# Plain sums of a graph network: packed node-tile numbers, runs of five rows, four staging buffers

### Which function is being tuned?

```python
for i in range(depth):                       # depth = 2
    h_self = x @ W1[i] + b1[i]
    h_nb = x @ W0[i] + b0[i]
    agg = jax.ops.segment_sum(h_nb[edge_src], edge_dst, num_segments=n)
    x = jnp.concatenate([h_self, agg], axis=-1) @ W2[i] + b2[i]
    x = x / jnp.std(x, axis=-1, ddof=1, keepdims=True)
...
messages = x[src] @ W + b
out = jax.ops.segment_sum(messages, dst, num_segments=num_nodes)
```

### What was edited?

`RUN` goes from 4 to 5: a gathered run holds 5 rows, PE does 15 matmuls for each tile of runs in place of 12, and there are 124 groups of four gathers in place of 144 in each plain sum. A row is 296 bf16 values (592 bytes) in place of 320 (640 bytes). Entries of the plan that stand for no run get a row number beyond the end; the gather has a bounds check that leaves those out, where before they read some row. `expand_rows` has four staging buffers in place of two, with its loops unrolled by 4 groups in place of 2, and loads the edge ids into four buffers. Once before the sums, DVE packs pairs of 16-bit node-tile numbers, so that four numbers, of a byte each, stand in 32 bits; PE loads two words for a group in place of eight numbers, and gets each number by a shift and a mask.

```diff
-RUN = 4
+RUN = 5
-ROW_W = 320
+ROW_W = 296
-KEY = ROW_W // 2 - 1
+KEY = DEG // 2 + 1
+NO_ROW = 1 << 20
+STAGES = 4
...
+def load_packed_tiles(nc, g, q):
+
+    words = GROUP // 4
+    _, values = nc.values_load_multi_w_load_instructions(
+        g.tile_row[:].bitcast(I32)[0:1, bass.ds(q * words, words)], engines=[mybir.EngineType.PE],
+        min_val=0, max_val=(NT - 1) * 0x01010101,
+        skip_runtime_bounds_check_because="each byte of a word is a node tile, at most NT - 1")
+    return [nc.s_assert_within((word >> (8 * n)) & 0x7F, 0, NT - 1,
+                               skip_runtime_bounds_check_because="a byte of a word is a node tile, at most NT - 1")
+            for word in values for n in range(4)]
...
 def load_run_plan(nc, g):
...
+            nc.vector.scalar_tensor_tensor(out=g.tile_row[:, 0:TP // 2], in0=wide_row[:, 1:TP:2], scalar=256.0,
+                                           in1=wide_row[:, 0:TP:2], op0=ALU.mult, op1=ALU.add).then_inc(packed, 1)
...
 def expand_rows(nc, g):
...
+            ROUNDS = 2 * STEPS // STAGES
...
-                with act.Fori(0, STEPS) as i:
-                    for r in range(2):
-                        q = i * 2 + r
+                with act.Fori(0, ROUNDS) as i:
+                    for r in range(STAGES):
+                        q = i * STAGES + r
                         act.wait_ge(stored[r], (i + 1) * 16)
                         copy(g.row_build[:, r, :, KEY], g.far_key[:, bass.ds(q * GROUP, GROUP)]).then_inc(keyed, 1)
                         act.wait_ge(expanded, q * 2 + 1)
                         keep_half(copy, 0, r).then_inc(kept0, 1)
                         act.wait_ge(onehot_t_ready, q + 1)
                         act.sem_inc(load_begun, 1)
-                        load_dloc_rows(nc, g, act, 0, q + 2, r, rows_loaded[r])
+                        load_ids(act, q + STAGES, r)
...
-                with pe.Fori(0, STEPS) as i:
-                    for r in range(2):
-                        q = i * 2 + r
-                        node_tiles = load_node_tiles(nc, g, mybir.EngineType.PE, q)
+                with pe.Fori(0, ROUNDS) as i:
+                    for r in range(STAGES):
+                        q = i * STAGES + r
+                        node_tiles = load_packed_tiles(nc, g, q)
                         pe.wait_ge(onehot_t_ready, q + 1)
                         for half, kept in enumerate((kept0, kept1)):
                             pe.wait_ge(kept, q + 1)
                             for k in range(half * HALF, (half + 1) * HALF):
                                 last = nc.tensor.matmul(
-                                    ps_rows[:, k:k + 1, 0:DEG], g.node_onehot_t[:, r, k, :],
+                                    ps_rows[:, k:k + 1, 0:DEG], g.node_onehot_t[:, r % 2, k, :],
                                     g.parts[:, bass.ds(node_tiles[k], 1), :], start=True, stop=True)
...
 def run_sums(nc, g):
...
                                 in_offset=bass.IndirectOffsetOnAxis(ap=g.run_stage[:, r, k:k + 1], axis=0),
+                                bounds_check=ROW_END - 1, oob_is_err=False,
                             ).then_inc(landed[r], 16)
```

More of the change, by code:

```diff
@@ L65 @@
 CHUNK_GROUPS = CHUNK // GROUP
+assert T % (4 * GROUP) == 0
 LAG = 3
@@ L76 @@
 BIG = 1e30
+WHOLE = float(1 << 23)
 LN_EPS = 1e-5
@@ L282, in run_plan_buffers @@
         sb(name, [NT, NT]) for name in ("edges", "runs", "runs_t", "row", "slot_t", "shift_t", "step_t", "zeros"))
-    plan.runs_i, plan.blocks_i = sb("runs_i", [NT, NT], I32), sb("blocks_i", [NT, 1], I32)
-    plan.total, plan.blocks, plan.supers, plan.first, plan.super_first, plan.super_end, plan.beyond = (
-        sb(name, [NT, 1]) for name in ("total", "blocks", "supers", "first", "super_first", "super_end", "beyond"))
+    plan.blocks_i = sb("blocks_i", [NT, 1], I32)
+    plan.total, plan.blocks, plan.supers, plan.first, plan.super_first, plan.super_end, plan.beyond, plan.run_count = (
+        sb(name, [NT, 1]) for name in ("total", "blocks", "supers", "first", "super_first", "super_end", "beyond", "run_count"))
     plan.of_super, plan.super_no, plan.step = (sb(name, [NT, S]) for name in ("of_super", "super_no", "step"))
     plan.reach = sb("reach", [NT, S + GROUP])
-    plan.node_first = sb("node_first", [NT, P])
+    plan.node_first, plan.run_end = sb("node_first", [NT, P]), sb("run_end", [NT, P])
     plan.reached = sb("reached", [NT, 2, GROUP, P])
-    plan.super_base, plan.run_row, plan.run_no = (sb(name, [P, S]) for name in ("super_base", "run_row", "run_no"))
+    plan.super_base, plan.run_row, plan.run_no, plan.no_run = (
+        sb(name, [P, S]) for name in ("super_base", "run_row", "run_no", "no_run"))
     plan.run_row_i = sb("run_row_i", [P, S], I32)
@@ L415, in _, with rounded_up_runs @@
                 done = Chain(dve, run_steps)
+                def rounded_up_runs(to, given):
+                    done(nc.vector.tensor_scalar(out=to, in0=given, scalar1=float(RUN - 1), scalar2=None,
+                                                 op0=ALU.add))
+                    done(nc.vector.tensor_scalar(out=to, in0=to, scalar1=1.0 / RUN, scalar2=0.5 / RUN - 0.5,
+                                                 op0=ALU.mult, op1=ALU.add))
+                    done(nc.vector.tensor_scalar(out=to, in0=to, scalar1=WHOLE, scalar2=None, op0=ALU.add))
+                    done(nc.vector.tensor_scalar(out=to, in0=to, scalar1=-WHOLE, scalar2=None, op0=ALU.add))
                 def rounded_up(to, whole, given, size):
@@ L437, in _ @@
                 rounded_up(plan.blocks[:], plan.blocks_i[:], plan.total[:], P)
-                rounded_up(plan.runs[:], plan.runs_i[:], plan.edges[:], RUN)
+                rounded_up_runs(plan.runs[:], plan.edges[:])
                 dve.sem_inc(run_given, 1)
@@ L446, in _ @@
                 done(nc.vector.tensor_reduce(plan.total[:], plan.runs_t[:], AX, ALU.add))
+                done(nc.vector.tensor_copy(plan.run_count[:], plan.total[:]))
                 rounded_up(plan.supers[:], plan.blocks_i[:], plan.total[:], P)
@@ L469, in _ @@
                                              op0=ALU.mult, op1=ALU.mult))
+                done(nc.vector.tensor_scalar(out=plan.run_end[:], in0=g.ones[0:NT, :],
+                                             scalar1=plan.run_count[:], scalar2=plan.first[:],
+                                             op0=ALU.mult, op1=ALU.add))
                 dve.sem_inc(run_given, 1)
@@ L484, in _ @@
                                              scalar1=1.0 / P, scalar2=None, op0=ALU.mult))
+                dve.sem_inc(run_given, 1)
+                dve.wait_ge(run_product, 6)
+                done(nc.vector.scalar_tensor_tensor(
+                    out=plan.no_run[:].rearrange(halves, h=2), in0=plan.run_no[:].rearrange(halves, h=2),
+                    scalar=1.0 / RUN, in1=b.ps_t[:, :, 0:S // 2], op0=ALU.mult, op1=ALU.subtract))
+                done(nc.vector.tensor_scalar(out=plan.no_run[:], in0=plan.no_run[:], scalar1=-0.5,
+                                             scalar2=float(NO_ROW), op0=ALU.is_ge, op1=ALU.mult))
+                done(nc.vector.tensor_tensor(plan.super_base[:], plan.super_base[:], plan.no_run[:], ALU.add))
+                done(nc.vector.tensor_tensor(plan.run_no[:], plan.run_no[:], plan.no_run[:], ALU.add))
                 dve.sem_inc(run_given, 1)
@@ L506, in _ @@
                 dve.wait_ge(run_starts_used, S // GROUP)
-                done(nc.vector.tensor_scalar(out=plan.run_row_i[:], in0=plan.run_row[:], scalar1=float(ROW_END),
-                                             scalar2=0.0, op0=ALU.min, op1=ALU.max))
+                done(nc.vector.tensor_scalar(out=plan.run_row_i[:], in0=plan.run_row[:], scalar1=0.0,
+                                             scalar2=None, op0=ALU.max))
                 dve.sem_inc(run_given, 1)
@@ L537, in _ @@
                     nc.tensor.transpose(plan.ps_turn[0:NT, 0:NT], square[:], ident).then_inc(run_product, 1)
-                for n, given in enumerate((plan.slot_t, plan.step_t, plan.node_first)):
+                for n, given in enumerate((plan.slot_t, plan.step_t, plan.node_first, plan.run_end)):
                     pe.wait_ge(run_given, n + 3)
                     for h in range(2):
-                        last = nc.tensor.matmul(b.ps_t[0:P if n == 2 else NT, h, 0:S // 2], given[:],
+                        last = nc.tensor.matmul(b.ps_t[0:P if n >= 2 else NT, h, 0:S // 2], given[:],
                                                 plan.of_super[:, h * (S // 2):(h + 1) * (S // 2)],
@@ L544, in _ @@
                     last.then_inc(run_product, 1)
-                pe.wait_ge(run_given, 6)
+                pe.wait_ge(run_given, 7)
                 def find_starts(i, q, r):
@@ L563, in _ @@
             def _(sp):
-                sp.wait_ge(run_given, 6)
+                sp.wait_ge(run_given, 7)
```

(67 more changed lines are left out.)

### Where does the old version spend its time?

How to read it: one execution, slowest core, us unless ns; L and a number is a source line. 1 busy time by engine, 2 the same in 40 slices (tenths; PEclk the granted TensorE clock), 3 DMA queues, 4 the chain that set the end, 5 groups by cost and what they waited for, 6 DMA issues and landing times. The chain is left out here.

```text
span 18810.1 us, 245102 instructions
## 1 busy us (share of the span) xinstructions
PE 8585.6 (46%) x55493; PEld 7174.5 (38%) x55494; DVE 10825.3 (58%) x22624; ACT 1796.8 (10%) x4271; POOL 10268.7 (55%) x10513
## 2 busy tenths in 40 slices
PE   0016203454444444444444465654445544554455
PEld 0005202444433444434444355554225422542255
DVE  8896014555555555545555666666446644664466
ACT  0000000000000000000000111111330133013300
POOL 0777744777737777567777277775007400740064
PEclk9999985555555555555555666666557755775576
DMA  0000013444433444333444333333778577856787
GB/s 7 1 1 2 2 33 84 104 103 105 103 66 104 105 104 105 74 96 104 103 104 102 71 100 99 100 99 74 210 216 259 148 212 215 260 146 189 216 254 184
DMA packets 1641161, 2192.40 MB, mean 117 GB/s; under 512 B 402376, under 2 KB 1130626, under 8 KB 1640584
## 3 DMA queue, kind: packets, MB, share of 16 engines
q0 software_dynamic: 446720, 1015.63, 23.1%
q1 hardware_dynamic: 970140, 765.62, 12.4%
q10 hardware_dynamic: 223920, 407.73, 7.9%
HBM read 1442.46 MB, written 475.96 MB: 102 GB/s over the span
## 5 line engine op out<-in xcount | busy, mean ns | idle before, releaser
L1386 POOL DMA_INDIRECT arena<-gat_table,idx_stage x5280 | 5208.8, 987 | 2380.3 <-issue 1647.7
L2072 POOL DMA_INDIRECT arena<-edge_rows,idx_stage x1728 | 1638.6, 948 | 3993.5 <-ACT idx_stage L2060 3507.6
L1314 PE MATMUL ps_sum<-arena 128*128 128x100 f32 x14080 | 3086.8, 409 | 499.2 <-DVE arena L1694 416.3
L1314 PEld LDWEIGHTS ps_sum<-arena 128*128 128x128 f32 x14080 | 2924.4, 316 | 567.7 <-issue 567.7
L1309 DVE TENSOR_TENSOR acc<-acc,ps_sum 128x100 f32 x7040 | 1808.5, 257 | 1452.0 <-issue 467.8
L1992 PE MATMUL ps_rows<-arena 128*128 x5280 | 1384.9, 443 | 1756.7 <-issue 1411.7
L1270 POOL DMA_INDIRECT arena<-kv_table,idx_stage x1760 | 1759.0, 999 | 767.0 <-issue 563.7
L605 POOL DMA_INDIRECT edge_pairs<-pair_stage,place_stage x1664 | 1600.6, 962 | 719.2 <-issue 506.5
L1501 PE MATMUL ps_dst<-arena 128*128 x5280 | 757.1, 189 | 2620.4 <-DVE arena L1300 2397.6
L2092 PE MATMUL ps_sum<-arena 128*128 128x96 bf16 (+1 forms) x20736 | 1341.5, 243 | 970.1 <-DVE acc L2125 910.8
L1501 PEld LDWEIGHTS ps_dst<-arena 128*128 128x128 bf16 x5280 | 549.8, 104 | 2937.7 <-issue 2786.5
(11 more groups left out here) (288 smaller groups left out, 9407.5 us busy)
## 6 DMA issues: line engine op xcount, KB each, us to landing
edge_rows<-acc SPq DMA_DIRECT2D x660, 640.0 KB, 3.5
dloc_rows<-dloc_row_dram ACTq DMA_DIRECT2D x1555, 256.0 KB
arena<-arena SPq DMA_DIRECT2D x660, 400.0 KB
arena<-gat_table,idx_stage POOLq DMA_INDIRECT x5280
arena<-kv_table,idx_stage POOLq DMA_INDIRECT x1760
arena<-edge_rows,idx_stage POOLq DMA_INDIRECT x1728, 4.1
edge_pairs<-pair_stage,place_stage POOLq DMA_INDIRECT x1664, 2.1
gat_table<-arena SPq DMA_DIRECT2D x42, 350.0 KB
```

Source lines behind the costliest of these rows:

```text
L1314: last = nc.tensor.matmul(ps_sum[:, k // 4, (k % 4) * P:(k % 4) * P + width], onehot[:, r, k, :], rows[:, r, k, 0:width], start=True, stop ...
L1386: nc.gpsimd.indirect_dma_start(out=g.gat_ring[:, r, k, :], out_offset=None, in_=g.gat_table[:, :], in_offset=bass.IndirectOffsetOnAxis(ap= ...
L2072: nc.gpsimd.indirect_dma_start(out=bf16_ring[:, r, k].rearrange("p s w -> p (s w)"), out_offset=None, in_=g.edge_rows[:, :], in_offset=bas ...
```

### How fast was the old version?

| | |
|---|---|
| median of 3 executions | 18806.57 us (18803.18 to 18808.27) |
| the profiled execution, its own time | 18811.89 us |
| its span in the profile | 18810.1 us |
| busy share of the span | PE 46%, PE weight load 38%, DVE 58%, ACT 10%, POOL 55% |
| first plain sum: first and last store begin, then the gathers | from 13183.5 us; gathers from 14119.8 us |
| last gather of the third plain sum | 18668.9 us |
| stretch 13250 to 14130 us (expand_rows): granted clock, DMA share, GB/s | 0.50, 0.73, 215 |
| stretch 14130 to 14860 us (run_sums): gathers begun | 568, or 142 groups of four |
| the same stretch: granted clock, DMA share, GB/s | 0.79, 0.89, 252 |

### What was predicted before the run?

The prediction took both stages to be bound by an engine's issue of work, not its arithmetic. From 18807 us it took 430 for expand_rows, 310 for run_sums and about 30 for lighter DMA: 18040 us, range 17720 to 18380.

### Did it help?

Faster: a run takes 2.8% less time than it did.

The changed kernel takes 18278.08 us (median of 4, 18269.4 to 18285.45) against 18807.42 us before: a ratio of 0.9717, 95% interval 0.9703 to 0.9732. That is 529 us less, against a forecast of 18040 us, which was 767 us less; it lies inside the stated range of 17720 to 18380 us. The profiled execution took 18277.13 us, its span 18275.4 us.

What follows compares the result with a forecast made beforehand.

Steps and rivals of the forecast that it cites:

- run_sums, 310 us forecast: In run_sums, POOL's issue of gathers stays the bound; 60 fewer groups at 5.14 us each save 310 us.
- Lighter DMA, 30 us forecast: Over the whole kernel, lighter DMA takes off about 30 us more.
- The bounds check as the strongest danger: In run_sums, each gather 0.6 us dearer costs 890 us; with register arithmetic saving nothing, 19200 us; slower given 0.05.
- expand_rows, 430 us forecast: In expand_rows, bound by issue and not arithmetic, 0.65 us saved per group makes 430 us for the stage.
- The jump back of the loop: In expand_rows, a jump adds 1.2 us; shared by four groups instead of two, it saves 0.3 us each.
- The packed numbers, 0.35 us a group: In expand_rows, six of eight register loads go, some fifteen shifts and masks come; 0.35 us saved, between nothing and 0.7.
- The other engines following: In expand_rows, four staging buffers alone buy little, since PE ends the period, but let the other engines follow.
- The floor of DMA, 3.1 us a group: In expand_rows, DMA busy 73.4% of 4.26 us makes the next floor 3.1 us; the new 3.6 us period stays above.

### Why the forecast held, and which steps of it failed

The main cause of the measured 529 us is two separate savings. The larger is runs of five rows: with runs of 4 rows put back in the changed kernel it took 334 us more (18612.5 against 18278.1 us), of which 311 us were in the stretches of gathers. The other is the packed node-tile numbers: with the eight unpacked numbers put back it took 186 us more (18463.9 us). By the ratios to the kernel before, the two are 329 and 181 us, each to some 30 us. They add up to about the whole, but neither was tried alone in the kernel before, and they lean on the rest: without the bounds check the changed kernel takes 73 to 102 us more.

The time fell inside the stated range, in its upper part: 18278 us, where 18040 us had been forecast. The forecast was too low by 238 us, and a saving of 198 us (660 times 0.3 us) by the longer loop, which did not come, is most of it. That it held all the same is owed to the width of the range.

**run_sums, 310 us forecast.** The forecast said that POOL's issue of gathers is the bound, that 60 groups fewer save their period of 5.14 us each, and that DVE's larger one-hot stays below it. For the changed kernel this held. With the check in place in both, 60 groups fewer saved 311 us (749.5 us a sum with runs of 4, 645.8 us with runs of 5). The period is 5.21 us with either length, though DMA moved 211 GB/s in the one and about 268 in the other, and DVE needs 4.7 us (2.82 us for the one-hot, 0.19 for the subtraction, four additions at 0.43). For the kernel before it held in the main part of each stretch only: 96 gathers in 120 us, or 5.0 us a group. Near the end of the third stretch, where entries without a run are still gathered, it was 80 in 120 us, or 6.0 us a group, with DMA busy for 0.97; the first stretch ends in the same way. The forecast's 5.14 us is the mean of the two.

Two small terms were missing. The bounds check adds 0.05 us to each gather (0.949 us without it, 1.00 us with it, with either length of run). Over 1,728 gathers that would be 86 us, but the slow end of each stretch went with it, so that with the check, narrow rows and runs of 4 the stretch of gathers was only 25 us longer in all (749.5 us a sum against 741), and the measured saving 286 us. And the dropped entries shorten the time behind the last gather, by 38 us in all from the kernel before to the changed one; without the check those tails came back.

**Lighter DMA, 30 us forecast.** No run isolates it. With unpacked numbers, but narrow rows, four staging buffers and long loops, the three stages of expand_rows took 2769 us against 2790 before, so all of that was worth 21 us there.

**The bounds check as the strongest danger.** The forecast gave the way to a slower kernel as a check that costs 0.6 us a gather. It cost 0.05 us, and taking it out made the kernel slower by 73 to 102 us: 44 us in the gathers and 45 us behind them in the traces. For most of the stage it runs faster without the check, 5.0 us a group, but near the end, where whole tiles of entries have no run and read one padding row, DMA was busy all the time at 224 GB/s.

**expand_rows, 430 us forecast, 199 us measured.** That PE's sequencer, which runs its register instructions and issues its matmuls, is the bound held: with node tiles fixed, so that PE loads and computes no number, the period fell from 3.94 to 2.98 us and the kernel to 17653 us. The size was wrong: of the two terms one did not come at all.

- The jump back of the loop, 1.2 us each and so 0.3 us less for a group: this step failed. It rested on gaps before the matmuls that alternated between 1.56 and 2.76 us in a loop of two groups. The sequencer's rows give the jump 0.36 us, and 0.77 us of the alternation to the load that follows the jump, 2.97 us against 2.20 us. What makes that load longer is open. A jump shared by four groups and not two should still save 0.09 us a group; but with PE's loop cut back from four groups to two, the changed kernel took 18280.5 us and not 18278.1: its loads of the packed numbers then took 0.90 us in the mean and not 1.00. "Runtime: NRT & Kernel Launch" of the Trainium skill says in its section on instruction fetch mechanics that a taken branch to a target outside the fetched pages stalls for a fetch. Whether PE's target lay inside them no run shows; 165 more jumps cost 2.4 us in all.
- The packed numbers, 0.35 us a group: the size was about right, its make-up wrong. The forecast counted eight register loads, of which six fall away. The program has one load instruction either way, of eight registers or of two. With unpacked numbers it took 2.64 us, with packed ones 1.00 us. So the short load gives 1.64 us, 0.27 us for each of six values. The 14 shifts and masks take 1.37 us back: all of a group that is not load grew from 1.57 us to 2.94 us, and the rows of two shifts or masks begin 0.097 us apart. What remains is 0.27 us, or 178 us in the three stages (2769 against 2591 us from first to last store). The gap before the matmuls shows only a part of this, 2.11 against 1.29 us, since the long load began beside the matmuls of the group before. The same section of the Trainium skill gives about 200 ns for each register of a load, which the page describes as one from HBM; here the numbers are loaded from SBUF, and the trace shows 0.27 us for each further one.
- The other engines following: they do. But no run has packed numbers with two staging buffers, so whether the others would have followed without the four wasn't tried.

**The floor of DMA, 3.1 us a group.** It had been worked out from a busy share of 73.4% of the period. The period of 3.94 us lies above it, and with fixed node tiles it came to 2.98 us, below it. The share is a poor ruler: it is 90% in the changed kernel at 220 GB/s, and the kernel with fixed tiles still moved 291 GB/s.

### What carries over to other kernels?

Where "issue" fills the gap in front of dynamic matmuls, look at the sequencer's own rows before pricing the gap: here one load of eight registers took 1.64 us more than one of two, and 14 shifts and masks took 1.37 us of that back. The gap and the stretch of the matmuls moved by much less (0.82 and 0.55 us), since part of a load can run beside matmuls. Packing pays only by the difference, and work that repeats for each matmul is worth moving away: with one mask for each word, which leaves out the right choice of rows, the kernel took 17853 us. Do not price a loop's end from an alternation of gaps: test it by changing the loop alone, and read the rows of the jump. Look at the end of a stage by itself: a mean period can hide two limits.

### What did the hardware show that was not expected?

- A register load by PE's sequencer grows with the number of values in one instruction, by 0.27 us for each (2.64 us for eight, 1.00 us for two). It begins as soon as the sequencer has issued the group's matmuls: with eight values a load that began at 13563.2 us ran beside matmuls that took from 13562.07 to 13564.17 us.
- The time of the same load varies with its place in the loop: 2.97 us behind the jump and 2.20 us elsewhere in the kernel before; mostly 0.9 us in the changed kernel, but 1.2 us or more for about one in four. The cause is open.
- A shift or mask is a row of 0.036 us and takes 0.097 us of the sequencer; the end of a loop takes 0.36 to 0.37 us, of which the branch's row is 0.208 us.
- When PE's program was lighter, the gap before its matmuls was no longer put down to issue, though it stayed about as long (1.21 us with one mask for each word, against 1.29): ACT, held up by stores that had yet to land, now ended it. Two values then loaded in 0.64 us in the mean, beside the matmuls.
- DMA's busy share rose from 0.73 to 0.89 between 13250 and 13750 us with unpacked numbers, at 206 GB/s against 216, that is with rows of 592 bytes, four buffers and long loops alone, and the landing of a store from 3.5 to 4.9 us. Nearly all of the rise is in the queue of the edge ids (24.4% to 41.0% between 13400 and 13900 us, for about 31 MB each). It cost nothing. Which of the three did it wasn't tried. With fixed tiles the same share reads 1.12, so a value near 0.9 is no sign of saturation in this profile.
- Without the bounds check, DMA moved 224 GB/s while busy all the time near the end of the gathers, against 303 GB/s at a share of 0.90 ahead of it; the kernel before fell from 261 to 200 GB/s in the same way. With the check the gathers near the end move nothing, so their entries hold no run and read the padding row where it is missing. That reading one row over and over is what slows DMA was not tested by itself.
- TensorE ran at its lower level, 1.2 GHz (a granted clock of 0.50), throughout expand_rows before and after. With one mask for each word the mean was 0.51 between 13250 and 13750 us, and with fixed tiles 0.59; there eight matmuls took 1.14 us in the timeline where it was at 2.4 GHz. Waits alone don't explain it, as they were longer before the change (2.15 us) at 0.50; no run isolates the cause.
